# Two transformer layers on one core: one program block for all stages, with the seams between stages interleaved by batch

### Which function is being tuned?

```python
x = L0_attn_hidden_states                      # (2, 512, 512)
xn = _layernorm(x)
x = x + linear_attention(xn) + lora_ffn(xn)    # layer 0
xn = _layernorm(x)
x = x + softmax_attention(xn) + swiglu(xn)     # layer 1

# linear attention, 32 heads of 128: q, k, v = silu(xn @ qkv_w.T), causal with a decay by head;
# out = (sigmoid(xn @ gate_w.T) * rmsnorm over all 4096 columns(attn)) @ out_w.T
# lora_ffn: xn @ kernel + bias + a low-rank term by group of tokens + a shared low-rank term
# softmax attention, 32 heads of 128: q, k, v with biases, rmsnorm of q and k, softmax, @ Wo + bo
# swiglu: every weight W = base + mean(|w - base|) * sign(w - base); W2(silu(W1 x) * (W3 x)), 1792 wide
```

### Which lines change?

- All stages are in one block. Each is now a set of functions by engine, and each tensor has a planned address, with those of the stages laid over one another where their lifetimes allow. Waits between stages are on semaphores.
- In the prelude the small factors load first, then the first batch's tokens, and the second batch's only after the kernel matrix; the first batch's norm, low-rank and base products come ahead of the second batch's norm.
- The last pair of linear attention is out of the loop. Its last unit, and the unit drained after it (both of batch 1), are interleaved with the norm of batch 0: the sums of squares, the scaling and the second layer norm go by batch. Softmax attention's first two units (batch 0) are interleaved with the norm of batch 1. The norm has four buffers for normalised tokens there instead of two, and banks in pQK, pV and pG for batch 0.
- The softmax stage's first weights load before linear attention has ended. The SwiGLU's second load waits on the last transposes instead of a block's end; its other engines wait for the last output additions.

```diff
 # norm_and_lora, the order of the loads
-            for h in range(BATCH):
-                sp.dma_start(xres[:, h * ST:(h + 1) * ST, :],
-                             x_in[h * SEQ:(h + 1) * SEQ, :].rearrange("(j p) n -> p j n", p=P)).then_inc(x_loaded[h], 16)
-                if h == 0:
...
+        sp.dma_start(las[:], las_in).then_inc(shared_loaded, 16)
+        sp.dma_start(lbs[:], lbs_in).then_inc(shared_loaded, 16)
+        tokens(0)
+        sp.dma_start(mask[:], mask_in).then_inc(mix_loaded, 16)
+        sp.dma_start(gate[:], gate_in).then_inc(mix_loaded, 16)
+        sp.dma_start(la, la_in).then_inc(la_loaded, 16)
+        sp.dma_start(ident[:], ident_in).then_inc(ident_loaded, 16)
+        sp.dma_start(lb, lb_in).then_inc(lb_loaded, 16)
+        sp.dma_start(kern[:], kern_in).then_inc(kern_loaded, 16)
+        tokens(1)
...
 # norm_and_lora, TensorE
+        mixed_a(0)
+        mixed_a(1)
+        pe.wait_ge(ident_loaded, 16)
+        for j in range(ST):
+            norm.transposes(pe, j)
+        pe.wait_ge(lb_loaded, 16)
+        mixed_b(0)
+        mixed_b(1)
+        pe.wait_ge(norm.xlo_done, ST)
+        pe.wait_ge(eff_lo, 2)
+        project_a(0)
+        norm.transposes(pe, ST)
+        norm.transposes(pe, ST + 1)
+        pe.wait_ge(k_lo, DC)
+        pe.wait_ge(eff_lo, 4)
+        base(0)
+        norm.transposes(pe, ST + 2)
+        norm.transposes(pe, ST + 3)
+        base(1)
...
 # two_layers, one block: TensorE's list at the seam
+                attn.run()
+                attn.project_qk(LAST, 1, 1)
...
+                between.square_sums(0)
...
+                attn.output(PAIRS, 0)
+                pe.wait_ge(lin.out_added, 8 * (PAIRS - 1) + 3)
+                attn.scores(LAST)
+                attn.project_v(LAST, 1, 1)
+                pe.wait_ge(lin.out_added, 8 * (PAIRS - 1) + 4)
+                attn.project_gate(LAST, 1, 1)
+                pe.wait_ge(between.ms_ready, 1)
+                attn.values(LAST, 3)
+                attn.scores(UNITS)
...
+                for j in range(ST):
+                    norm.transposes(pe, j)
+                attn.values(UNITS, 0)
+                pe.wait_ge(norm.xlo_done, ST)
+                after.project_qk(0, 0, 0, 0)
+                pe.wait_ge(lin.pr_done, 3 * UNITS)
+                attn.output(PAIRS, 1)
+                pe.wait_ge(lin.sq_added, UNITS)
+                between.weight_sums(pe)
+                between.square_sums(1)
+                pe.wait_ge(soft.wv_lo_done, 1)
+                after.project_v(0, 0, 0)
+                after.norms(0)
+                after.project_qk(1, 0, 1, 0)
+                after.project_v(1, 0, 1)
+                pe.wait_ge(lin.out_added, 8 * PAIRS)
+                pe.wait_ge(between.ms_ready, 2)
+                pe.wait_ge(between.coeff_ready, 1)
+                for j in range(ST, TT):
+                    norm.transposes(pe, j)
+                after.scores(0, over_norm=True)
+                after.norms(1)
+                after.run()
+                swiglu[4](pe)
 # VectorE's list at the seam, its first part
+                between.mean_squares(dve, 0)
+                attn.add_out(PAIRS, 0, (0, 1))
+                between.inverse_root(dve, 0)
+                between.produce(dve, 0, lin.out_added)
...
+                between.statistics(dve, 1)
+                attn.decayed(LAST, 3)
+                between.statistics(dve, 2)
+                between.statistics(dve, 3)
+                attn.decayed_low(LAST)
+                norm.variances(dve, 0)
+                attn.low_v(LAST, 2)
+                attn.low_qk(LAST)
+                norm.scales(dve, 0)
+                dve.wait_ge(lin.gate_done, UNITS - 1)
+                dve.wait_ge(lin.o_lo_done, PAIRS)
+                for j in range(ST):
+                    norm.normalise(dve, j)
...
 # binary_swiglu
+                if first and p == 1:
+                    sp.wait_ge(soft.tr_done, 4 * UNITS)
...
+        pe.wait_ge(soft.out_added, TT * PAIRS)
```

More of the change, by code:

```diff
@@ L154, in deviations, with high @@
                                   ACT.Sqrt).then_inc(self.std_ready, 1)
[L156 to L168, removed]
+    def high(self, act, j):
+        act.wait_ge(self.xt_done, j + 1)
+        self.nc.scalar.activation(self.m.xT_hi[:, :, j * P:(j + 1) * P], self.turned(j), ACT.Copy).then_inc(self.xhi_done, 1)
@@ new lines, in norm_and_lora @@
+    ae_lo = sbuf("ae_lo", [P, DC, GROUPS * RANK], f32r)
+    be_hi = sbuf("be_hi", [P, 2, D], f32r)
+    be_lo = sbuf("be_lo", [P, 2, D], f32r)
+    ax = sbuf("ax", [P, TOK])
+    ax_hi = sbuf("ax_hi", [P, TOK], f32r)
+    ax_lo = sbuf("ax_lo", [P, TOK], f32r)
+    norm = LayerNorm(nc, m, sem, sbuf, "ln0", [pS[:, j, :] for j in range(ST)] + [pQK[:, 0, :], pQK[:, 1, :], pV[:], pG[:]], 2)
+    x_loaded = [sem("x_loaded_0"), sem("x_loaded_1")]
+    ident_loaded = sem("ident_loaded")
+    mix_loaded = sem("mix_loaded")
@@ new lines, in norm_and_lora @@
+    la_loaded = sem("la_loaded")
+    lb_loaded = sem("lb_loaded")
+    shared_loaded = sem("shared_loaded")
+    kern_loaded = sem("kern_loaded")
+    sel_loaded = sem("sel_loaded")
+    bias_loaded = sem("bias_loaded")
+    shared_done = sem("shared_done")
+    shared_out = sem("shared_out")
+    kern_ready = sem("kern_ready")
+    mix_ready = sem("mix_ready")
+    k_hi = sem("k_hi")
+    k_lo = m.k_lo
+    eff_done = sem("eff_done")
+    eff_hi = sem("eff_hi")
+    eff_lo = sem("eff_lo")
+    ax_done = sem("ax_done")
@@ new lines, in sync, with gpsimd, square, difference @@
+        h.tables, h.run = tables, run
+        return h
+    def gpsimd(pool):
+        def square(U, b):
+            pool.wait_ge(sq_done, U)
+            nc.gpsimd.tensor_tensor(sq_acc[:, b, :], sq_acc[:, b, :], sq[:], ALU.add).then_inc(sq_added, 1)
+        def difference(c):
+            pool.wait_ge(sums_loaded, 32 * c + 32)
+            nc.gpsimd.tensor_tensor(sw[:], sw[:], sm[:], ALU.subtract).then_inc(diff_done, 1)
+        def pair(t, first=False, last=False, final_square=True):
+            split_low0(nc, m, pool, 2 * t + 1, 1)
+            if not first:
+                square(4 * t, 1)
+            difference(2 * t)
+            square(4 * t + 1, 0)
+            square(4 * t + 2, 0)
+            pool.wait_ge(o_hi_done, t + 1)
+            nc.gpsimd.tensor_tensor(o_lo[:], raw_o[:], o_hi[:].bitcast(f32), ALU.subtract).then_inc(o_lo_done, 1)
+            difference(2 * t + 1)
+            if not last:
+                split_low0(nc, m, pool, 2 * t + 2, 0)
+            if final_square:
@@ L526, in pair, with run @@
                 square(4 * t + 3, 1)
[L527 to L528 removed]
+            if not last:
+                split_values_low0(nc, m, pool, t + 1)
+        def run():
             pool.wait_ge(acc_zero, 2)
@@ new lines, in run, with scalar, split_high, split_values_high @@
+            pair(PAIRS - 1, last=True, final_square=False)
+        h = Helpers()
+        h.run, h.square = run, square
+        return h
+    def scalar(act):
+        def split_high(tp, p):
+            act.wait_ge(w_loaded[p], 16 * tp + 16)
+            ge(act, gate_done, 4 * tp + p - 1)
+            nc.scalar.activation(w_hi[p][:].rearrange("p k c n -> p (k c n)"), raw[:, p].rearrange("p k n -> p (k n)"),
+                                 ACT.Copy).then_inc(w_hi_done, 1)
+        def split_values_high(tp):
+            act.wait_ge(wv_loaded, 16 * tp + 16)
+            ge(act, v_done, 4 * tp)
+            nc.scalar.activation(wv_hi[:], raw_v[:], ACT.Copy).then_inc(wv_hi_done, 1)
+        def earlier(U, u):
+            for i, (a, z, _) in enumerate(PIECE):
+                ge(act, pr_done, 3 * (U - 1) + i + 1)
+                if i == 0:
+                    ge(act, pv_done, U - 1)
+                nc.scalar.activation(pr_hi[:, a:z], pr[:, a:z], ACT.Copy).then_inc(pr_hi_done, 1)
+        def gated(U, u):
+            act.wait_ge(gt_done, U)
+            ge(act, sq_added, U - 1)
+            nc.scalar.activation(sq[:], pS[:, 3, :], ACT.Square).then_inc(sq_done, 1)
+            v = (u - 1) % 4
+            nc.scalar.activation(g_hi[:, v, :], gt[:], ACT.Copy).then_inc(g_hi_done, 1)
+        def silu_qk(U):
+            act.wait_ge(q_done, U + 1)
+            ge(act, qk_lo_done, U)
+            nc.scalar.activation(qk[:, 0, :], pQK[:, 0, :], ACT.Silu).then_inc(qk_silu, 1)
+            act.wait_ge(k_done, U + 1)
+            nc.scalar.activation(qk[:, 1, :], pQK[:, 1, :], ACT.Silu).then_inc(qk_silu, 1)
+        def high_qk(U):
+            act.wait_ge(qk_silu, 2 * U + 2)
+            ge(act, s_done, 3 * U)
+            nc.scalar.activation(qk_hi[:], qk[:], ACT.Copy).then_inc(qk_hi_done, 1)
+        def high_v(U, block):
+            act.wait_ge(v_done, U + 1)
+            ge(act, v_lo_done, U)
+            nc.scalar.activation(v[:].rearrange("p i n -> p (i n)"), pV[:], ACT.Silu).then_inc(v_silu, 1)
+            act.wait_ge(v_silu, U + 1)
+            ge(act, pv_done, U - 1)
```

(267 more changed lines are left out.)

2209 lines of the change are left out of this document (1066 added, 1143 removed), and 4 rows, old and new, of the table AT_SOFTMAX.

### What does the profiler show before the change?

One profiled execution on the slowest core, in us unless ns is written; L12 is line 12 of the kernel. 1 busy time (PEld: TensorE's weight loads), 2 busy tenths in 40 slices (PEclk: granted clock), 3 DMA queues, 4 the chain that ended last, 5 costly groups with the idle time before them and its releaser, 6 DMA issues. The chain is left out here.

```text
span 2749.8 us, 41402 instructions
## 1 busy us (share of the span) xinstructions
PE 2683.6 (98%) x14090; PEld 2299.0 (84%) x14090; DVE 1761.2 (64%) x2670; ACT 1748.2 (64%) x2614; POOL 649.5 (24%) x393
## 2 busy tenths in 40 slices
PE   8999999999999999969999999999999999998999
PEld 6888888888888888857888888888888888886777
DVE  4455555555555555566777777777777777775665
ACT  2666666666666666637777787777777787772332
POOL 4433333333333333321111111110111111102331
PEclk9999999999999999989999999999999999999999
DMA  2211111111111111010000000000000000003221
GB/s 115 100 53 49 56 58 49 49 57 58 58 58 58 58 58 58 28 51 8 32 31 31 31 31 31 16 14 31 31 31 31 31 31 31 8 15 107 92 92 46
DMA packets 40064, 128.40 MB, mean 47 GB/s; under 512 B 5280, under 2 KB 5408, under 8 KB 39648
## 3 DMA queue, kind: packets, MB, share of 16 engines
q1 hardware_dynamic: 40032, 128.00, 13.4%
HBM read 125.88 MB, written 2.10 MB: 47 GB/s over the span
## 5 line engine op out<-in xcount | busy, mean ns | idle before, releaser
L47 PE MATMUL pQK<-xT_hi,w_hi 128*128 128x512 f32 x1024 | 409.2, 400 | 4.3 <-DVE xT_lo L117 2.0
L49 PE MATMUL pQK<-xT_hi,w_lo 128*128 128x512 f32 x1024 | 401.7, 392 | 0.0
L48 PE MATMUL pQK<-xT_lo,w_hi 128*128 128x512 f32 x1024 | 400.6, 391 | 0.0
L47 PE MATMUL pV<-wv_hi,xT_hi 128*128 128x256 f32 x1024 | 292.8, 286 | 0.0
L49 PE MATMUL pV<-wv_hi,xT_lo 128*128 128x256 f32 x1024 | 289.6, 283 | 0.0
L48 PE MATMUL pV<-wv_lo,xT_hi 128*128 128x256 f32 x1024 | 289.5, 283 | 0.0
L967 POOL TENSOR_TENSOR w_lo<-raw,w_hi 128x512 fp32r<-128x512 f32 x64 | 82.0, 1302 | 764.2 <-ACT w_hi L999 764.2
L507 POOL TENSOR_TENSOR sq_acc<-sq_acc,sq 128x512 f32<-128x512 f32 x64 | 82.6, 1291 | 761.1 <-ACT sq L563 761.1
L47 PEld LDWEIGHTS pQK<-xT_hi,w_hi 128*128 128x128 f32 x1024 | 193.8, 189 | 42.4 <-issue 3.1
L49 PEld LDWEIGHTS pQK<-xT_hi,w_lo 128*128 128x128 f32 x1024 | 193.5, 189 | 41.8
L627 DVE TENSOR_TENSOR pr<-pS,decay 128x512 f32<-128x512 f32 (+1 forms) x128 | 73.9, 619 | 238.7 <-PE pS L49 236.5
(11 more groups left out here) (220 smaller groups left out, 7225.4 us busy)
## 6 DMA issues: line engine op xcount, KB each, us to landing
raw<-in_w SPq DMA_DIRECT2D x32, 768.0 KB, 4.4
raw_v<-in_v SPq DMA_DIRECT2D x32, 512.0 KB, 5.3
raw_o<-in_o SPq DMA_DIRECT2D x32, 512.0 KB, 4.2
raw<-in_w SPq DMA_DIRECT2D x32, 512.0 KB, 5.8
sw<-in_sum_w SPq DMA_DIRECT2D x32, 336.0 KB, 2.9
sm<-in_sum_m SPq DMA_DIRECT2D x32, 336.0 KB, 3.4
acc<-in_fw SPq DMA_DIRECT2D x14, 512.0 KB, 3.6
acc<-in_fm SPq DMA_DIRECT2D x14, 512.0 KB, 4.5
```

Of the source, the lines that this page charges most:

```text
L47: nc.tensor.matmul(dst, a_hi, b_hi, start=first, stop=False)
L48: nc.tensor.matmul(dst, a_hi, b_lo, start=False, stop=False)
L49: return nc.tensor.matmul(dst, a_lo, b_hi, start=False, stop=last)
```

### What were the times without the change?

| | before |
|---|---|
| time, median of 3 | 2754.05 us |
| the profiled execution's own time | 2751.62 us |
| its span | 2749.8 us |
| TensorE busy | 2683.6 us (98%) |
| VectorE busy | 1761.2 us (64%) |
| ScalarE busy | 1748.2 us (64%) |
| GpSimd busy | 649.5 us (24%) |
| mean granted TensorE clock | 0.992 |

### What did the forecast say?

The prediction took TensorE to bound the kernel, with idle time at the seams removable. Its terms, 18 + 6 + 4 + 3 = 31 us, led from 2754 to 2723 us, with a range of 2710 to 2738 us.

### Did it help?

The kernel now needs 0.62% less time.

The changed kernel takes 2736.3 us (median of four runs, 2735.76 to 2736.51) against 2753.94 us before (2752.3 to 2757.01). The ratio is 0.9938, with a 95% interval from 0.9926 to 0.995: 17.6 us less. The profiled execution took 2736.22 us, its span is 2734.4 us.

The account below looks back on a forecast made before the run.

Parts of the forecast that it names:

- What bounds the kernel: Whole kernel: TensorE busy 2683.6 us of 2749.8 us, so 66.2 us of idle time is removable, besides time at lower clock.
- 18 us of idle time and 6 us of clock back at the first seam: Seam from linear to softmax attention: interleaving fills TensorE's waits, returning 18 us of 24.0 us idle and 6 us of clock.
- 4 us in the prelude: Prelude: loading the small LoRA factors first shortens the first matmul's 7.4 us wait, and work by batch helps; 4 us.
- 3 us at the start of the SwiGLU: Going to the SwiGLU, longest split-weight wait 4.9 us: earlier loads and no block end save 3 us.
- The loops keep their time: Loops over the heads, holding nearly all the work: their order stays and the change acts on the seams; no term.
- The way to the other side: First seam: VectorE's longer ordered list stalls TensorE, the clock falls, the last pair loses more: 2762 us; chance of slower 0.03.

### Why the direction was right and the size was not

The change made the kernel 17.6 us faster, 2736.3 against 2753.94 us. The forecast was 31 us, to 2723 us, and its range of 2710 to 2738 us just held the result. That it did is partly luck: the first seam gave a third of its term and the last term had the wrong sign, while the prelude gave more than its term and the loops, which had none, gave 3.8 us. The main cause of the gain is twofold. The interleaving at the seam from linear to softmax attention gives TensorE matmuls while the second layer norm runs: with the lists at that seam put back in the old order, all else kept, the kernel took 2743.97 us, 7.7 us more. The new order of the prelude is the other part: alone in the kernel before it took 2748.17 against 2753.34 us, 5.2 us less, and in the traces 6.5 us lie ahead of the seam. Two more parts nearly cancel: a loop that was not to change became 3.8 us shorter, and the way to the SwiGLU 4.2 us longer.

**What bounds the kernel, that TensorE's idle time at the seams is what can be gained.** Right in the main. TensorE has no wait between the prelude and the last pair of linear attention in either trace, and the gain sits at the ends of stages, but for 3.8 us in the softmax loop. Those were not forecast and are neither idle time nor time at a lower clock, the two things that the forecast allowed for.

**18 us of idle time and 6 us of clock back at the first seam.** This step failed in its size, in both terms. That seam gained 8.5 us between two matmuls that both kernels have (129.9 against 121.4 us): 7.6 us of idle time (28.2 against 20.6 us) and 0.9 us of clock (the same matmuls busy for 101.70 against 100.82 us). The old wait for normalised tokens, 13.1 us, and the issue gap of 3.4 us did go, as said. Against them stand three waits for splits by VectorE, of 5.5, 4.9 and 4.0 us, of which the last two had been 2.2 and 2.0 us. The forecast had named VectorE's ordered list as the limit, and took its amount of work for the measure. Two things made these waits long, and neither was the amount of VectorE's own work:

- GpSimd held VectorE up. While it added the output bias, three splits of the scores took 4.48 us, and four normalisations 3.86 us. With those additions left out, and VectorE's list the same, they took 1.61 and 1.92 us, TensorE's waits for the low halves of the scores and of the normalised tokens fell from 4.9 and 4.0 to 2.0 and 0.5 us, and the kernel took 2726.47 us, 9.8 us less. The Trainium skill, in "SBUF — State Buffer", section "Who interferes with whom", says that a VectorE instruction with two SBUF inputs contends with a GpSimd instruction that reads SBUF, and that one in a two-port mode, which tensor_scalar can enter, contends with GpSimd too, where whichever issues first blocks the other fully. The splits are of the first kind, and the normalisations are tensor_scalar; the durations with and without GpSimd agree with the rule, though no trace here shows the mode or the ports. The kernel before paid for such additions too, at another place, so the 9.8 us is what they cost in the changed kernel and not what the change lost.
- ScalarE's order. The square root of the norm's variances stood ahead of the last unit's v, and ScalarE waited 2.69 us for it. With that one line moved behind v, TensorE's wait for v_lo fell from 5.5 to 2.6 us and the kernel took 2732.57 us, 3.7 us less, though one more table load was needed. (Of the 3.7 us, about 1 us can be the difference between executions of the same seam.) Such a load took 1.28 us; the Trainium skill, in "ScalarE: Activation LUTs", section "What ACT_TABLE_LOAD costs", has about 1283 ns for the load itself, and the trace agrees. The section adds a drain of about 1380 ns to every switch; that doesn't show here, where the operation behind a load started 1.29 us after the load did.

The clock was also counted too high. Of the 10 us that were weighted as lost at the lower clock, 6 us were to come back and 0.9 us did. TensorE still sits idle for 4.0 to 5.5 us at a time, and the granted clock in the four stretches of 20 us at the new seam is 0.83, 0.83, 0.91 and 0.83. Without the bias additions it was at full in one of them, and the same matmuls were busy for 96.87 us, 4.0 us less than in the changed kernel.

**4 us in the prelude.** The mechanism was right and the term too small: the first load's wait fell from 7.4 to 3.2 us, which is the 4 us. All idle time up to the last pair fell by 5.5 us, from 10.0 to 4.5 us, and the busy time by 1.0 us, for 6.5 us in the trace; timed alone, the new order gave 5.2 us.

**3 us at the start of the SwiGLU.** This failed in its sign: that part became 4.2 us longer. The forecast counted earlier loads as a gain and put nothing on what they set going. They let GpSimd's first subtraction start at 2484.43 us, in the moment in which VectorE makes the first weights, whose two operations went from 1.42 to 3.50 us and the split behind them from 1.23 to 2.12 us. In the kernel before that subtraction had waited for its load until after TensorE's first matmul of the SwiGLU. TensorE's wait grew from 4.9 to 7.7 us. With GpSimd held until that split was made, the durations were 1.42 and 1.23 us again, the wait 4.7 us and this part 3.1 us shorter; the kernel took 2733.95 us, 2.4 us less, of which up to 1 us can be the difference between two sets of timings. The rest of the loss lies in busy time, 40.2 us before against 41.8 us after and 41.7 us with GpSimd held: the granted clock of this part is 0.95, 0.91 and 0.92. Why it falls further than before wasn't tested.

**The loops keep their time.** This holds for linear attention. In the softmax loop a pair of heads takes 77.40 us instead of 77.65 us, 3.8 us in all: TensorE's busy time there fell from 1160.3 to 1155.4 us at full clock in both, while its idle time rose from 4.5 to 5.6 us. That gain hides most of the loss at the SwiGLU. Most of the difference lies in the matmuls of the values, 391 instead of 395 ns each. It is there with the old order at the seam as well, and moving the buffers of the probabilities in the kernel before did not bring it (395 ns, 2755.55 against 2752.84 us). Its cause is open.

**The way to the other side.** New waits on VectorE at the seam, by which the kernel would take 2762 us, did come, but with 14.4 us, of which 4.2 us had been there before, they cost less than the 16.5 us of waits that went.

### What carries over to other kernels?

When stages are interleaved, the waits that vanish are easily counted, and the gain is what is left after the new ones: look in each engine's ordered list for what the neighbouring stage puts ahead of an operation that TensorE needs. Look also at what runs beside it: here GpSimd's spare work did no harm where VectorE was reading PSUM or idle. A load that comes earlier can start that work at the worst moment. Lay the traces side by side at the same matmuls, since a gain in one stage (here 3.8 us in a loop) can hide a loss in another (here 4.2 us).

### What did the runs show of the hardware that was not expected?

- Four VectorE normalisations took 1.91 us with GpSimd idle and 3.86 us beside it; three splits from SBUF took 1.61 and 4.48 us. VectorE's additions from PSUM took 0.69 us either way (at 1219.62 us, beside GpSimd's splits). It isn't always VectorE that loses: beside the same splits a VectorE split of 128x1024 took 1.22 us, as it does with GpSimd idle, and the two GpSimd splits took 3.52 us where the same two took 2.55 us at 1172.68 us.
- Shorter idle times give back more than their length where they also keep the clock up: 5.9 us less waiting at the seam went with 9.8 us less time, and with 4.0 us less busy time of the same matmuls. By how much is not steady: the same lists at this seam had 100.8 us of busy time in one trace and 98.1 us in another.
- Matmuls of one shape on the same data took 391 ns in one build and 395 ns in another, at full clock and without waits, over the whole softmax loop. With what else differs in that loop it is 3.8 us, and the cause was not found.
